# A vision block on one core: a new order of the two-tile slots, and chunk 0's loads dealt to two queues

**Profiler page.** The page is one execution under the profiler, slowest core; times in us unless marked ns, Lnnn a source line. Parts: engine busy times, 40 slices in busy tenths (PEclk is TensorE's granted clock), DMA queues, the critical chain, the costliest instruction groups (busy, mean ns, idle before and its releaser), DMA issues.

```text
span 147.8 us, 2694 instructions
## 1 busy us (share of the span) xinstructions
PE 136.5 (92%) x1028; PEld 109.6 (74%) x1028; DVE 72.8 (49%) x147; ACT 56.1 (38%) x115; POOL 46.8 (32%) x126
## 2 busy tenths in 40 slices
PE   7999999999998799998999995999997999999970
PEld 6677777768676694786887683887876888888850
DVE  3211312775965987729840647703987403330141
ACT  3001122715225855546357433555205451525100
POOL 6301103032097305870353206404147505320022
PEclk9999999999999999999999999999999999999999
DMA  4999999000000000000010010010001100110011
GB/s 147 386 395 403 309 430 415 27 0 4 0 0 7 0 2 2 0 13 0 0 40 0 0 35 4 0 35 0 4 0 35 35 0 0 34 40 4 0 35 35
DMA packets 4386, 10.64 MB, mean 72 GB/s; under 512 B 630, under 2 KB 1942, under 8 KB 3862
## 3 DMA queue, kind: packets, MB, share of 16 engines
q1 hardware_dynamic: 4224, 10.43, 18.8%
q10 hardware_dynamic: 150, 0.05, 0.2%
HBM read 9.26 MB, written 1.21 MB: 71 GB/s over the span
## 4 chain that ended last, share of the span: by engine, by line
PE 65%; DVE 15%; POOL 9%; DMA 4%; issue 3%; ACT 2%; SPq 1%; POOLq 0%; ACTq 0%
PE bank_s L555 22%; PE bank_z L585 9%; DVE recip L890 5%; POOL rstd L330 5%; PE bank_w L585 5%; PE bank_z L433 4%; DMA first<-in_first 4%; PE bank_o L433 3%; PE bank_p L450 2%; PE bank_p L451 2%; PE bank_s L480 2%; PE bank_w L433 2%; PE bank_o L528 2%; DVE n L912 2%; PE bank_o L529 2%
## 5 line engine op out<-in xcount | busy, mean ns | idle before, releaser
L555 PE MATMUL bank_s<-hnT,w 128*128 128x256 f32 (+1 forms) x160 | 33.1, 365 | 1.3 <-ACT hnT L768 1.3
L555 PEld LDWEIGHTS bank_s<-hnT,w 128*128 128x128 f32 x160 | 28.5, 190 | 5.3 <-ACT hnT L768 2.0
L585 PE MATMUL bank_z<-w,act 128*128 128x256 f32 x112 | 26.3, 382 | 0.0
L758 ACT ACTIVATE act<-bank_s,columns_sb 128x256 f32<-128x256 f32 (+1 forms) x40 | 16.2, 455 | 19.1 <-PE bank_s L555 18.9
L585 PEld LDWEIGHTS bank_z<-w,act 128*128 128x128 f32 x112 | 20.7, 190 | 3.0 <-issue 0.3
L330 POOL TENSOR_TENSOR rstd<-var,exponents 128x3 f32<-128x3 f32 (+1 forms) x10 | 10.4, 1041 | 33.4 <-DVE var L903 33.3
L768 ACT ACTIVATE hnT<-bank_s,columns_sb 128x128 f32<-128x128 f32 (+1 forms) x20 | 7.9, 447 | 18.8 <-PE bank_s L539 18.8
L348 POOL TENSOR_TENSOR fvar<-fmv,quarter_eps 128x1 f32<-128x1 f32 (+1 forms) x10 | 3.4, 340 | 30.1 <-DVE fmv L932 30.1
L749 ACT ACTIVATE probs<-bank_s 111x888 f32<-111x888 f32 (+1 forms) x11 | 9.2, 886 | 6.7 <-PE bank_s L480 6.7
L720 ACT ACTIVATE signs<-bank_p 111x40 f32<-111x40 f32 (+1 forms) x11 | 2.3, 206 | 24.8 <-PE bank_p L452 24.7
L883 DVE TENSOR_TENSOR probs<-probs,allowed 111x888 f32<-111x888 f32 (+1 forms) x11 | 11.4, 1040 | 0.6 <-ACT probs L749 0.6
(11 more groups left out here) (114 smaller groups left out, 213.3 us busy)
## 6 DMA issues: line engine op xcount, KB each, us to landing
xT<-in_patches SPq DMA_DIRECT2D x9, 288.0 KB, 7.0
q<-in_fc_q SPq DMA_DIRECT2D x2, 1024.0 KB, 12.9
s<-in_fc_scales SPq DMA_DIRECT2D x2, 1024.0 KB, 14.9
out<-fin SPq DMA_DIRECT2D x9, 128.0 KB, 1.7
first<-in_first SPq DMA_DIRECT2D x2, 544.0 KB, 5.8
first<-in_first SPq DMA_DIRECT2D x2, 272.0 KB, 3.0
wvp<-in_wvp SPq DMA_DIRECT2D x1, 296.0 KB, 7.2
wo<-in_wo SPq DMA_DIRECT2D x1, 256.0 KB, 8.1
```

The lines of the kernel that those rows point to most:

```text
L555: last = mm(block[:, i], w1[:, e, f * 128:(f + 1) * 128], hnT[p % 2][:, e, 0:n], start=(e == 0), stop=(e == E2 - 1))
L585: last = mm(z_bank(b)[0:w, 0:D], act2[:, f, in_pair(b)], w2[:, f, :], start=(f == 0), stop=(f == FB - 1))
L758: last = act.activation(act2[:, f, 0:pair_width(p)], hidden_block(p, j)[:, i], ACT.Silu, bias=b1_col[:, f:f + 1])
```

**Starting point.**

- time, median of 3 runs: 150.28 us (149.62 to 150.78)
- profiled execution: its own time, its span: 149.49 us, 147.8 us
- granted TensorE clock: 1.00
- TensorE matmul busy: 136.5 us (92%), 1028 instructions
- VectorE, ScalarE, GpSimd busy: 72.8, 56.1, 46.8 us
- chain that ended last, by engine: PE 65%, DVE 15%, POOL 9%, DMA 4%, issue 3%, ACT 2%
- loads `first<-in_first` of 272 KB (2), median issue to landing: 3.0 us
- loads `first<-in_first` of 544 KB (2), median issue to landing: 5.8 us

**Task.**

```python
tokens = einsum('bnd,ed->bne', patchify(x, 16), W) + b          # 768 -> 256
h = concat([cls, tokens], axis=1) + pos_embedding                # 37 tokens an image

paths = sigmoid(h @ Wp + bp).reshape(B, T, 8, 5)                 # 8 heads, depth 5
agree = pq * pk + (1 - pq) * (1 - pk)
sim   = cumprod(agree, axis=-1).sum(-1) / 5                      # causal mask, softmax
attn  = softmax(where(mask, -inf, sim))
h = layernorm(h + (attn @ (h @ Wv)) @ Wo)

g = layernorm(h) * ln_gamma + ln_beta
y = silu(g @ dequant(fc1_q, fc1_scales) + fc1_bias)              # 256 -> 1024
h = layernorm(h + 0.5 * (y @ dequant(fc2_q, fc2_scales) + fc2_bias))
```

**Change tried.** Each engine's list between the tile pairs is put in another order; the operations stay. On GpSimd `undo` gets two columns and is computed with the powers of the normalisation, under a semaphore of its own, so that `carry_over` has two steps left. Of chunk 0's four loads two go to ScalarE's queue: the second half of channel 0, and, behind the small `columns` load, channel 2. One of the six warm-up products falls away.

```diff
-    KEEP_BUSY = 6
+    KEEP_BUSY = 5
...
             def patch_block(chunk, c):
                 sp.dma_start(xT[:, chunk - 1, c], patches_in[chunk - 1, c]).then_inc(x_in[chunk - 1][c], 16)
 
-            for ih in range(KC):
-                sp.dma_start(first[:, 0, ih], first_in[0, :, ih]).then_inc(first_half_in[ih], 16)
-            for c in range(1, C):
-                sp.dma_start(first[:, c], first_in[c]).then_inc(first_in_sem[c - 1], 16)
+            sp.dma_start(first[:, 0, 0], first_in[0, :, 0]).then_inc(first_half_in[0], 16)
+            sp.dma_start(first[:, 1], first_in[1]).then_inc(first_in_sem[0], 16)
             for c in range(C):
                 patch_block(1, c)
             sp.dma_start(wvp[:], wvp_in_rows).then_inc(wvp_in, 16)
...
             def norm_powers(b):
                 w = width(b)
                 pool.wait_ge(var3_ready, b + 1)
+                if b > 0:
+                    pool.wait_ge(n2_ready, b)
                 pool.tensor_tensor(rstd3[0:w, :], var3[0:w, :], exponents[0:w, :], ALU.pow).then_inc(rstd3_ready, 1)
+                pool.wait_ge(rstd3_ready, b + 1)
+                if b > 1:
+                    pool.wait_ge(carry_step, 2 * (b - 2) + 1)
+                pool.tensor_tensor(undo[0:w, b % 2:b % 2 + 1], rstd3[0:w, 0:1], rstd3[0:w, 2:3], ALU.mult).then_inc(undo_ready, 1)
 
             def carry_over(b):
                 w = width(b)
-                pool.wait_ge(rstd3_ready, b + 1)
-                pool.tensor_tensor(undo[0:w, :], rstd3[0:w, 0:1], rstd3[0:w, 2:3], ALU.mult).then_inc(carry_step, 1)
                 pool.wait_ge(n2_ready, b + 1)
-                pool.wait_ge(carry_step, 3 * b + 1)
+                pool.wait_ge(undo_ready, b + 1)
                 if b > 3:
                     pool.wait_ge(res_ready, b - 3)
-                pool.tensor_scalar(carry[b % 4][0:w, :], n2[b % 2][0:w, :], undo[0:w, 0:1], 1.0, ALU.mult,
+                pool.tensor_scalar(carry[b % 4][0:w, :], n2[b % 2][0:w, :], undo[0:w, b % 2:b % 2 + 1], 1.0, ALU.mult,
                                    ALU.mult).then_inc(carry_step, 1)
-                pool.wait_ge(carry_step, 3 * b + 2)
+                pool.wait_ge(carry_step, 2 * b + 1)
                 pool.tensor_tensor(carry[b % 4][0:w, :], carry[b % 4][0:w, :], b2_quarter[0:w, :], ALU.add).then_inc(carry_step, 1)
...
             attention_out(0)
-            project(3, 1, at=range(2, 3))
             values_and_signs(6)
-            project(3, 1, at=range(3, 5))
-            values_and_signs(7)
-            attention_out(1)
             score(4)
             score(5)
-            weigh(1)
+            project(3, 1, at=range(2, 3))
+            attention_out(1)
+            values_and_signs(7)
+            project(3, 1, at=range(3, KT))
             turn_normed(0)
             turn_normed(1)
-            project(3, 1, at=range(5, KT))
+            weigh(1)
             hidden_layer(0)
-            attention_out(2)
 
             turn_phi(6)
             turn_phi(7)
+            attention_out(2)
             first_feed_forward_out()
             values_and_signs(8)
-            sum_first_z()
-            attention_out(3)
-            values_and_signs(9)
             score(6)
             score(7)
+            sum_first_z()
+            values_and_signs(9)
+            attention_out(3)
+            feed_forward_out(1, 0)
             weigh(2)
-            feed_forward_out(1, 0)
             turn_normed(2)
...
         @block.scalar
         def _(act):
+            act.dma_start(first[:, 0, 1], first_in[0, :, 1]).then_inc(first_half_in[1], 16)
             act.dma_start(columns_sb[:], columns_in).then_inc(columns_in_sem, 16)
+            act.dma_start(first[:, 2], first_in[2]).then_inc(first_in_sem[1], 16)
             act.wait_ge(bias_step, 1)
...
             projected(6)
-            projected(7)
             exponentials(4)
             exponentials(5)
+            projected(7)
             normed_columns(0)
             normed_columns(1)
             activated(0)
 
             phi_columns(3)
+            act.preload_act_table(ACT.Exp)
             first_parts()
             projected(8)
-            act.preload_act_table(ACT.Exp)
-            projected(9)
             exponentials(6)
             exponentials(7)
+            projected(9)
...
             tokens(3, 0)
+
+            keep_allowed(2)
+            keep_allowed(3)
+            normalise(0)
             normalise_ctx(1)
-
-            normalise(0)
-            keep_allowed(2)
             normed(0)
-            keep_allowed(3)
             products(6)
             normalise(1)
+            normed(1)
+            tokens(3, 1)
             products(7)
-            normed(1)
+            keep_allowed(4)
+            keep_allowed(5)
             normalise_ctx(2)
-            normalise_ctx(3)
-            tokens(3, 1)
             second_weights(0)
             second_weights(1)
+
             normalise(2)
-            keep_allowed(4)
+            normalise_ctx(3)
             normed(2)
-            keep_allowed(5)
-
+            products(8)
             sum_up(0)
-            products(8)
+            products(9)
             normalise(3)
             final(0)
             normed(3)
-            products(9)
             normalise_ctx(4)
             normalise_ctx(5)
+            sum_up(1)
+            normalise(4)
...
```

More of the change, by code:

```diff
@@ L134, in vit_block @@
         rstd3 = sb("rstd3", [128, 3])
-        undo = sb("undo", [128, 1])
+        undo = sb("undo", [128, 2])
         n2 = [sb(f"n2_{i}", [128, D]) for i in range(2)]
@@ L181, in vit_block @@
         rstd3_ready, n2_ready = sem("rstd3_ready"), sem("n2_ready")
-        carry_step, n2T_psum, hnT_ready = sem("carry_step"), sem("n2T_psum"), sem("hnT_ready")
+        carry_step, undo_ready = sem("carry_step"), sem("undo_ready")
+        n2T_psum, hnT_ready = sem("n2T_psum"), sem("hnT_ready")
         y_psum, act_ready, z_psum = sem("y_psum"), sem("act_ready"), sem("z_psum")
@@ L364, in _ @@
             norm_powers(2)
+            subset_products(8)
             carry_over(2)
-            subset_products(8)
+            subset_products(9)
             final_power(0)
@@ L370, in _ @@
             carry_over(3)
-            subset_products(9)
             final_power(1)
@@ L666, in _ @@
             values_and_signs(10)
-            feed_forward_out(2, 1)
             score(8)
@@ L671, in _ @@
             turn_normed(4)
+            feed_forward_out(2, 1)
+            attention_out(5)
             feed_forward_out(3, 0)
-            attention_out(5)
-            turn_phi(10)
             feed_forward_out(3, 1)
             turn_normed(5)
+            turn_phi(10)
+            attention_out(6)
             hidden_layer(2)
-            attention_out(6)
             feed_forward_out(4, 0)
@@ L682, in _ @@
             weigh(4)
+            turn_normed(6)
             feed_forward_out(4, 1)
-            turn_normed(6)
             attention_out(7)
             feed_forward_out(5, 0)
+            weigh(5)
             feed_forward_out(5, 1)
@@ L690, in _ @@
             attention_out(8)
-            weigh(5)
             hidden_layer(3)
+            feed_forward_out(6, 0)
             turn_normed(8)
             attention_out(9)
-            feed_forward_out(6, 0)
             feed_forward_out(6, 1)
+            feed_forward_out(7, 0)
             turn_normed(9)
-            feed_forward_out(7, 0)
             feed_forward_out(7, 1)
@@ L827, in _ @@
             normed_columns(4)
+            normed_columns(5)
             phi_columns(5)
-            normed_columns(5)
             activated(2)
@@ L910, in normed @@
                     dve.wait_ge(n2T_psum, b - 1)
-                    dve.wait_ge(carry_step, 3 * (b - 2) + 2)
+                    dve.wait_ge(carry_step, 2 * (b - 2) + 1)
                 ts(n2[b % 2][0:w, :], bank_o[0:w, 0:D], mv[0:w, 0:1], rstd3[0:w, 1:2], ALU.subtract, ALU.mult).then_inc(n2_ready, 1)
@@ L919, in residual @@
                     dve.wait_ge(z_psum, 2 * b + 2)
-                dve.wait_ge(carry_step, 3 * b + 3)
+                dve.wait_ge(carry_step, 2 * b + 2)
                 if b > 0:
@@ L1007, in _ @@
             normed(3)
-            products(9)
             normalise_ctx(4)
             normalise_ctx(5)
+            sum_up(1)
+            normalise(4)
+            final(1)
+            normed(4)
             keep_allowed(6)
-            sum_up(1)
             keep_allowed(7)
-            final(1)
-            normalise(4)
-            normed(4)
             products(10)
+            normalise_ctx(6)
             sum_up(2)
+            normalise(5)
+            normalise_ctx(7)
             final(2)
-            normalise_ctx(6)
-            normalise(5)
             normed(5)
-            normalise_ctx(7)
+            sum_up(3)
+            normalise(6)
+            final(3)
+            normed(6)
             keep_allowed(8)
-            sum_up(3)
             keep_allowed(9)
-            final(3)
```

(8 more changed lines are left out.)

**Outcome.** The edit saved 3.5% of the run time.

The kernel after takes 145.49 us (median of 4 runs, 144.48 to 146.12), against 150.53 us (4 runs, 149.62 to 151.87) for the kernel before, run beside it: ratio 0.965, 95% interval 0.956 to 0.975. It is faster by 3.5%; the forecast was 1.2%. Without the longest run of the kernel before (151.87) its median is 150.28 us and the gain 3.2%. The profiled execution took 145.08 us, with a span of 143.4 us against 147.8. The work is the same: TensorE is busy 136.5 us in both, VectorE 72.8 us in both. What shrank is TensorE's idle time.

What follows compares the result with a forecast made beforehand. The prediction took TensorE to bound the kernel from 7 us on. Its sum was 150.3 - 2.2 (later waits) + 0.4 (chunk 0's arrival) = 148.5 us, range 146.4 to 151.2.

Steps and rivals of the forecast that it cites:

- The step that failed: Later slots: of TensorE's 4.4 us of waits behind normed rows, hnT and ctxT, 2.2 us come back.
- The mechanism: Later slots: all work stays and only TensorE's waits can go, through the new order; 2.2 us expected back.
- The other side that was feared: Channel 1 lands 1.0 us later; new waits replace old, keep_allowed ahead of the first normalise delaying attention_out(1); some 152 us.
- The reason that fell: Later slots: the new order computes undo before it is wanted, one source of the 2.2 us; no size of its own.
- The start: Chunk 0's loads on two queues: channel 1 may land about 1 us later, issued some 0.4 sooner; likeliest +0.4 us.
- the two terms: The forecast's sum: -2.2 us for TensorE's later waits and +0.4 us for chunk 0's arrival.

**Why the prediction was right in its direction and too small.**

**The main cause.** The new order of the lists made the kernel faster; of the rest of the change no run shows a gain. With the loads and the warm-up put back to those of before, the kernel takes 145.38 us, ratio 0.972 (0.967 to 0.977); with the whole change 145.49 us, ratio 0.965 (0.956 to 0.975), and the two intervals overlap. TensorE's idle time after 30 us falls from 5.18 to 0.96 us, by 4.22 us, and the way from the first product of chunk 1 to the last product falls from 132.05 to 127.31 us, by 4.74 us. What the half microsecond beyond the waits is made of stays open: an output product right behind a wait takes 0.70 us and not 0.60, but hidden layers of 7.17 us stand behind a wait and behind none, and with the order in one slot alone the way shrank by 0.23 us less than the idle time.

**The step that failed: how much of the waits comes back.** The forecast named TensorE's waits behind the normed rows, hnT and ctxT, 4.4 us, as what the order could take away, and then took half of them, 2.2 us, with no row behind the half. Of these 4.4 us 0.7 were left, so 3.7 came back, and 0.5 us more behind `probs` and `phi_k`, which the forecast had not counted: 4.22 us in all. The mechanism was right, its size was not. Each wait could have been checked against the new lists by the durations at hand: for each, what stands between producer and consumer now, and how long that takes. Two such checks, each with a run that moves it:

- hnT ahead of the first hidden layer. ScalarE needs 0.82 us behind the turning (in the trace before). The new list puts weigh(1), 1.66 us of products (47.84 to 49.50 us in the trace after), between the two. With weigh(1) moved back in front of the turning, and nothing else touched, a wait of 1.07 us for hnT appeared where there was none.
- The normed rows. Waits behind them fell from 2.37 to 0.69 us. The largest, 1.02 us ahead of the turning of row block 7, had a reciprocal with its product, 1.5 + 0.4 us, ahead of the statistics on VectorE; the new list puts it behind them, into the time in which GpSimd takes the powers. But with four such reciprocals put first again on VectorE alone, this place lost only about 0.1 us: the new order of TensorE has weigh(5) ahead of the turning, 4.3 us of products where there were 3.6, and that covers the longer way. The kernel took 147.37 us, with 2.87 us of idle time, since two other places cost 1.15 and 0.76 us. So the reciprocals' new place keeps the new order from losing 1.9 us there; a wait of the kernel before that it took away is shown nowhere.

The two other waits of the later slots read the same way, though no run moved them alone. The 0.61 us ahead of the turning of block 5: sixteen products of the feed-forward stand ahead of it now, 3.6 us, where eight and a turning of `phi` made 2.1. The 0.90 us for hnT ahead of the third hidden layer: a turning of `phi` and `attention_out(6)` now stand between, 1.2 us, where nothing stood. That the exponentials are issued sooner and that VectorE's second product is out of the way were reasons of the forecast too; no run tested either alone.

**Waits add up, one by one.** With the new order in a single slot, around the first hidden layer, the kernel took 147.93 us, ratio 0.989; 1.65 us of idle time were gone (5.18 to 3.53 us), and the later waits of 0.61, 0.90 and 1.02 us were unchanged and only came earlier. So work that runs ahead did not run into the next wait; VectorE, busy half the time, had room for it, but that this is the reason was not tested.

**The other side that was feared.** Two uses of the causal mask now stand ahead of the first statistics on VectorE (2.06 us in the trace after), and attention_out(1) does wait for the normed rows: 0.49 us, a new wait, of the kind that was feared. It replaces 1.42 us between 47 and 50 us (0.27, 0.74 and 0.41), so the trade is good.

**The reason that fell: undo.** Computing `undo` early was counted among the sources of the gain. Put back inside the later step, the kernel took 144.96 us with the same 0.96 us of idle time.

**The start: wrong in direction, near nil in sum.** The forecast had channel 1 land later on two queues, and added 0.4 us. It landed earlier or as early: at 5.5 to 6.1 us in five traces with two queues, at 6.1, 7.0 and 7.2 us in three with one. By itself the dealing of the loads gave a ratio of 1.001 (0.998 to 1.004), so the term was about 0. The earlier landing was no use either, since TensorE works at channel 0 until after channel 1 has landed; it did so, without a wait for channel 1, in two of the three traces with one queue as well. "Trainium Kernel Development and Optimization" of the Trainium skill, section Key Constraints, states that DMAs from the several queues run on the same 16 DMA engines and interleave, and that several issuers only save issue time. The unchanged total agrees. Channel 1's earlier landing goes with its earlier issue, at 1.23 and not 1.70 us, but how much of it is due to that and how much to the second queue no run separates.

With what was measured in the place of the two terms, the sum would have read 150.3 - 4.7 + 0 = 145.6 us; measured were 145.49.

What stays open: the 2.6 us of waits that went beyond the one slot were not divided further by runs, slot by slot, except that VectorE's reciprocal is ruled out as the main cause at block 7.

**What to carry to other kernels.**

Where one engine is busy 92% of the span and the trace lists each of its waits, treat a reordering as a list of single waits: for each, add up what the new list puts between producer and consumer, and count the wait as gone if that exceeds the producer's chain. Look at the busy engine's own list first: at the longest wait here, more of its products ahead of the consumer were enough. Where that list has no room, a long operation of a helper engine belongs into the time in which that engine waits for a third one, not ahead of the chain that the busy engine needs (1.15 and 0.76 us at two places here). A load that lands sooner is worth at most what its consumer waited for it: 0.3 us in the trace before, whatever it gains.

**What was not expected of the hardware.**

The pace of TensorE's first products differs between executions of the same program part. Five traces of kernels that have the same loads and the same TensorE list up to the end of chunk 0 began chunk 1 at 10.57 us (undo put back), 10.77 us (reciprocals first), 11.39 us (after), 11.82 us (loads alone) and 12.94 us (weigh(1) moved). The rows of the slowest:

```profile
7.24 1.17 PE L419 MATMUL bank_o<-first 128*128 128x288 f32 x2
8.20 1.99 PE L425 MATMUL bank_p<-first 128*128 128x288 f32 x4
10.03 1.13 PE L425 MATMUL bank_o<-first 128*128 128x288 f32 x4
```

and the same products in the fastest:

```profile
5.19 0.69 PE L415 MATMUL bank_o<-first 128*128 128x288 f32 x2
...
6.69 1.13 PE L421 MATMUL bank_p<-first 128*128 128x288 f32 x4
7.66 1.13 PE L421 MATMUL bank_o<-first 128*128 128x288 f32 x4
```

Four products take 0.97 us from start to start once the pace is full, and 1.83 us in the slow stretch (8.20 to 10.03), nearly twice as long. The granted clock stands at 1.00 in all these stretches, so the profile's clock rows do not show it. "TensorE: Matmul & The Clock Gate" of the Trainium skill, Part 1, says that the array starts at half its clock and that recent activity releases it; the ratio of the two paces agrees, but no row here shows the level itself. With a spread of 2.4 us among equal starts, one trace can't settle what a change of the first 10 us is worth; the timed runs of the loads alone could.
